# Q, K and V made transposed for four batches at a time, their bf16 terms kept in DRAM, and the two score halves of the attention run back to back

**Profile.** How to read it: one execution, slowest core, us unless ns; L and a number is a source line. 1 busy time by engine, 2 the same in 40 slices (tenths; PEclk the granted TensorE clock), 3 DMA queues, 4 the chain that set the end, 5 groups by cost and what they waited for, 6 DMA issues and landing times. The chain is left out here.

```text
span 809.0 us, 17194 instructions
## 1 busy us (share of the span) xinstructions
PE 709.5 (88%) x5631; PEld 633.6 (78%) x5631; DVE 603.2 (75%) x1216; ACT 532.6 (66%) x1062; POOL 481.5 (60%) x857
## 2 busy tenths in 40 slices
PE   3799999999859999999999436999997999999696
PEld 3799999999846667776765235998887999899695
DVE  3688778878658888888886584887775878687484
ACT  4777777777456767776775114777685778686482
POOL 3365665665544555555553256677766776676763
PEclk9799999999969999999999656999998999999899
DMA  8555555554000111111111065676665677676420
GB/s 251 165 179 175 167 169 174 180 160 154 1 1 30 41 47 41 46 41 42 41 43 47 26 215 171 215 249 207 197 210 192 186 244 228 221 231 208 133 73 2
DMA packets 62504, 109.24 MB, mean 135 GB/s; under 512 B 9521, under 2 KB 44592, under 8 KB 62416
## 3 DMA queue, kind: packets, MB, share of 16 engines
q1 hardware_dynamic: 54624, 94.55, 36.8%
q0 software_dynamic: 6976, 13.30, 5.2%
q10 hardware_dynamic: 816, 0.30, 0.1%
HBM read 98.92 MB, written 14.42 MB: 140 GB/s over the span
## 5 line engine op out<-in xcount | busy, mean ns | idle before, releaser
L128 DVE TENSOR_TENSOR w_lo<-w_in,w_hi 128x512 fp32r<-128x512 f32 x138 | 118.7, 862 | 0.0
L1137 ACT ACTIVATE hidden<-wide,b_cols 128x256 f32<-128x256 f32 x184 | 77.0, 469 | 51.9 <-PE wide L134 51.9
L132 PE MATMUL bank<-w_hi,hidden_hi 128*128 128x256 f32 x368 | 107.9, 293 | 0.0
L132 PE MATMUL wide<-slotT_hi,w_hi 128*128 128x256 f32 x368 | 104.5, 284 | 1.4 <-DVE slotT_lo L128 1.4
L133 PE MATMUL bank<-w_lo,hidden_hi 128*128 128x256 f32 x368 | 105.7, 287 | 0.0
L134 PE MATMUL bank<-w_hi,hidden_lo 128*128 128x256 f32 x368 | 105.5, 287 | 0.0
L133 PE MATMUL wide<-slotT_lo,w_hi 128*128 128x256 f32 x368 | 104.4, 284 | 0.0
L134 PE MATMUL wide<-slotT_hi,w_lo 128*128 128x256 f32 x368 | 104.2, 283 | 0.0
L377 ACT ACTIVATE dots_hi<-wide,inv_norm 128x384 fp32r<-128x384 f32 x96 | 55.9, 582 | 51.6 <-PE wide L134 49.9
L1040 POOL DMA_INDIRECT out<-finished,scatter_ids x46 | 55.7, 1211 | 50.5 <-POOL scatter_ids L1037 34.4
L1017 POOL DMA_INDIRECT normed<-normed_rows,gather_ids x46 | 63.3, 1377 | 35.5 <-POOL gather_ids L1028 35.5
(11 more groups left out here) (201 smaller groups left out, 2155.3 us busy)
## 6 DMA issues: line engine op xcount, KB each, us to landing
w_in<-in_L_ffn_W SPq DMA_DIRECT2D x46, 1024.0 KB, 5.6
xT_in<-in_xT SPq DMA_DIRECT2D x32, 512.0 KB, 3.6
xin<-in_x SPq DMA_DIRECT2D x32, 512.0 KB, 3.5
residual_rows<-row SPq DMA_DIRECT2D x32, 128.0 KB, 1.7
normed_rows<-row SPq DMA_DIRECT2D x32, 128.0 KB, 1.7
b_rows<-in_L_ffn_b SPq DMA_DIRECT2D x23, 128.0 KB, 4.9
hb_all<-in_tok_wT SPq DMA_DIRECT2D x4, 256.0 KB, 6.6
qT<-max_T SPq DMA_DIRECT2D x64, 4.0 KB, 1.7
```

Of the source, the lines that this page charges most:

```text
L128: return nc.vector.tensor_tensor(dst, src, hi_part.bitcast(fp32), ALU.subtract)
L132: nc.tensor.matmul(acc, a_hi, b_hi, start=first, stop=False)
L1137: last = nc.scalar.activation(hidden[:, c, :], wide[:, p, (c % 2) * SLOT_TOKENS:(c % 2 + 1) * SLOT_TOKENS], ACT.Silu, bias=b1_cols[k][:, c ...
```

**Timings so far.**

| what | value |
|---|---|
| median of 3 runs | 810.59 us (805.86 to 814.69) |
| profiled execution, its own time / its span | 810.71 us / 809.0 us |
| TensorE, VectorE, ScalarE, GpSimd busy in the span | 88%, 75%, 66%, 60% |
| 100 to 250 us (mostly the first part): PE, DVE, ACT, POOL busy | 137.6, 113.2, 99.4, 84.8 us of 150 |
| 280 to 360 us (attention): PE, DVE, ACT, POOL busy | 78.2, 69.7, 57.0, 47.5 us of 80 |
| granted TensorE clock in these two stretches | 0.95, 1.00 |
| score-maxima instructions (two in a batch) between 300 and 420 us | 37 |
| first part: mean of a GpSimd subtract or add of 128x256, of an ACT copy of 128x384, of a DVE residual of 128x384 | 0.74, 0.58, 0.61 us |
| first part: mean of a matmul with 256, 288, 384 columns | 0.28, 0.296, 0.335 us |

**Computes.**

```python
h = token_mix(x)                                   # x: [32, 4, 128, 256] -> h: [32, 128, 256]
xn = layernorm(h)
Q = (xn @ Wq + bq).reshape(b, s, 16, 16)           # 16 heads of 16
K = xn @ Wk + bk                                   # [b, s, 16], shared by the heads
V = xn @ Wv + bv
scores = einsum('bqhd,bkd->bhqk', Q, K) / sqrt(16)
context = einsum('bhqk,bkd->bqhd', softmax(scores), V)
h = h + context.reshape(b, s, 256) @ Wo + bo
h = h + top1_experts(layernorm(h))
```

**Modification.** Q, K and V are computed transposed: weights are the stationary operand, four batches (512 tokens) the moving one, in three tiles of 128 output rows (K and V share the first, Q fills the other two). Each tile is cut into its three bf16 terms by ScalarE, VectorE and GpSimd, and the terms are stored in DRAM; V alone is transposed back by TensorE. In the attention, the rows that hold Q and K (`qT`, `kT`) are loaded from DRAM, for four batches at a time, in place of the casts, the TensorE transposes and the copies. The attention's steps are reordered: on PE both transposed halves run back to back, then both score halves; ACT runs both exponentials back to back, and DVE both maxima. The values, their way back and the output product get PSUM banks of their own. The row maxima are sent by one transfer from ACT's queue. The squares of the first part are written over their input.

```diff
+    q_terms = nc.dram_tensor("q_terms", [GROUPS2, 3, TILES - 1, P, GW], bf16, kind="Internal").ap()
+    k_terms = nc.dram_tensor("k_terms", [GROUPS2, 3, DK, GW], bf16, kind="Internal").ap()
...
-        qkv_w = sbf("qkv_w", [P, KC, QKV])
-        qkv_w_hi, qkv_w_lo = sbf("qkv_w_hi", [P, KC, QKV], fp32r), sbf("qkv_w_lo", [P, KC, QKV], fp32r)
-        qkv_bias = sbf("qkv_bias", [P, QKV])
...
-        square = [sb1(f"square{k}", [P, NV, F]) for k in range(2)]
...
-        xnT_hi = [sb1(f"xnT_hi{k}", [P, KC, P], fp32r) for k in range(2)]
-        xnT_lo = [sb1(f"xnT_lo{k}", [P, KC, P], fp32r) for k in range(2)]
+        xnT_hi = [sb1(f"xnT_hi{k}", [P, KC, GW], fp32r) for k in range(2)]
+        xnT_lo = [sb1(f"xnT_lo{k}", [P, KC, GW], fp32r) for k in range(2)]
+        qkv_w_hi, qkv_w_lo = sb1("qkv_w_hi", [P, KC, TILES * P], fp32r), sb1("qkv_w_lo", [P, KC, TILES * P], fp32r)
+        rest = [sb1(f"rest{k}", [P, GW]) for k in range(2)]
+        terms = [sb1(f"terms{k}", [P, 3, GW], bf16) for k in range(TILES)]
+        vT = sb1("vT", [DK, GW])
...
+        xnT_ps, qkv_ps = bank[0], [bank[1], wide[:, 3, :]]
+
+
+        def tile_at(t):
+            g, n = divmod(t - GROUP - 1, GROUP)
+            return (g, n) if 0 <= g < GROUPS2 and t >= GROUP + 1 else None
...
+                def store_terms(g, n):
+                    i = TILES * g + n
+                    sp.wait_ge(low_done, i + 1)
+                    if n == 0:
+                        sp.dma_start(k_terms[g].rearrange("a d t -> d a t"), terms[n][K_ROWS, :, :]).then_inc(terms_stored[n], 16)
+                    else:
+                        sp.dma_start(q_terms[g, :, n - 1].rearrange("a p t -> p a t"), terms[n][:, :, :]).then_inc(terms_stored[n], 16)
+
+                for b in range(2, B + GROUP + 5):
                     if b < B:
                         load_x(b)
                         load_xT(b)
+                    if (at := tile_at(b - 3)) and at[1] < TILES:
+                        store_terms(*at)
+                for n in range(TILES):
+                    sp.wait_ge(terms_stored[n], 16 * GROUPS2)
...
+                def terms_low(g, n):
+                    i = TILES * g + n
+                    gp.wait_ge(mid_done, i + 1)
+                    gp.tensor_tensor(terms[n][:, 2, :], rest[i % 2][:, :], terms[n][:, 1, :],
+                                     ALU.subtract).then_inc(low_done, 1)
...
-                def qkv(b):
-                    k = b % 2
-                    pe.wait_ge(xnT_lo_done, b + 1)
-                    wait(pe, qkv_stored, b)
-                    pe.wait_ge(qkv_w_split, 1)
+                def qkv_tile(g, n):
+                    i, k = TILES * g + n, g % 2
+                    if n == 0:
+                        pe.wait_ge(xnT_lo_done, GROUP * (g + 1))
+                        pe.wait_ge(qkv_w_split, 1)
+                    if n == 1:
+                        wait(pe, v_done, g)
+                    else:
+                        wait(pe, rest_done, i - (1 if n == 0 else TILES - 2))
+                        wait(pe, vT_done, g + (1 if n else 0))
                     for c in range(KC):
-                        last = split_products(qkv_ps[:, 0:QKV], xnT_hi[k][:, c, :], xnT_lo[k][:, c, :],
-                                              qkv_w_hi[:, c, :], qkv_w_lo[:, c, :], c == 0, c == KC - 1)
+                        cols = slice(n * P, (n + 1) * P)
+                        last = split_products(qkv_ps[n % 2][:, 0:GW], qkv_w_hi[:, c, cols], qkv_w_lo[:, c, cols],
+                                              xnT_hi[k][:, c, :], xnT_lo[k][:, c, :], c == 0, c == KC - 1)
                     last.then_inc(qkv_ready, 1)
 
+                def v_transposes(g):
+                    pe.wait_ge(vT_done, g + 1)
+                    pe.wait_ge(rest_done, TILES * g + 2)
+                    for j in range(GROUP):
+                        last = nc.tensor.transpose(qkv_ps[1][:, j * DK:(j + 1) * DK], vT[:, j * P:(j + 1) * P],
+                                                   ident[0:DK, 0:DK])
+                    last.then_inc(v_back, 1)
+
                 pe.wait_ge(gp_setup, 9)
-                for t in range(B + 2):
-                    if 0 <= t - 2:
+                for t in range(B + GROUP + 1):
+                    if 0 <= t - 2 < B:
                         xn_transposes(t - 2)
                     if 0 <= t - 1 < B:
                         mix(t - 1)
                     if t < B:
                         dots(t)
                         from_base(t)
-                    if 0 <= t - 2:
-                        qkv(t - 2)
+                    if at := tile_at(t):
+                        if at[1] < TILES:
+                            qkv_tile(*at)
+                        else:
+                            v_transposes(at[0])
...
+                def terms_high(g, n):
+                    i = TILES * g + n
+                    act.wait_ge(qkv_ready, i + 1)
+                    if g > 0:
+                        act.wait_ge(terms_stored[n], 16 * g)
+                    act.wait_ge(const_done, 16 * CONSTS)
+                    if n == 0:
+                        wait(act, v_back, g)
+                        nc.scalar.activation(vT[:, :], qkv_ps[0][V_ROWS, 0:GW], ACT.Identity,
+                                             bias=qkv_bias[V_ROWS, 0:1]).then_inc(vT_done, 1)
+                    nc.scalar.activation(terms[n][:, 0, :], qkv_ps[n % 2][:, 0:GW], ACT.Identity,
+                                         bias=qkv_bias[:, n:n + 1]).then_inc(high_done, 1)
...
+                def terms_rest(g, n):
+                    i = TILES * g + n
+                    dve.wait_ge(high_done, i + 1)
+                    wait(dve, low_done, i - 1)
+                    nc.vector.scalar_tensor_tensor(out=rest[i % 2][:, :], in0=qkv_ps[n % 2][:, 0:GW], scalar=qkv_bias[:, n:n + 1],
+                                                   in1=terms[n][:, 0, :], op0=ALU.add, op1=ALU.subtract).then_inc(rest_done, 1)
+                    dve.wait_ge(rest_done, i + 1)
+                    nc.vector.tensor_copy(terms[n][:, 1, :], rest[i % 2][:, :]).then_inc(mid_done, 1)
+
+                def v_copy(g):
+                    dve.wait_ge(v_back, g + 1)
+                    nc.vector.tensor_copy(v_all[:, g * GROUP:(g + 1) * GROUP, 0:DK],
+                                          qkv_ps[1][:, 0:GROUP * DK].rearrange("p (j d) -> p j d", d=DK)).then_inc(v_done, 1)
...
-        q_parts = sb2("q_parts", [P, HEADS, TERMS, DK], bf16)
-        k_parts = sb2("k_parts", [P, TERMS, DK], bf16)
-        q_rest = sb2("q_rest", [P, HEADS, DK])
-        k_rest = sb2("k_rest", [P, DK])
-        v_one = sb2("v_one", [P, 32])
-        def sb4(name, shape, dt):
-            return [part2.enter_context(nc.sbuf_tensor(f"{name}{k}", shape, dt)) for k in range(4)]
-        qT = sb4("qT", [SROWS + MPARTS, HEADS, P], bf16)
-        kT = sb4("kT", [SROWS + MPARTS, P], bf16)
+        Q_TERM, K_TERM = (0, 0, 0, 1, 1, 2), (2, 0, 1, 0, 1, 0)
+        qT = sb2("qT", [SROWS + MPARTS, HEADS, GW], bf16)
+        kT = sb2("kT", [SROWS + MPARTS, GW], bf16)
...
+        pv_ps, back_ps, attn_ps, small_ps = bank[0], bank[1], bank[2], bank[3]
...
+                def load_group(g):
+                    k = g % 2
+                    wait(sp, sT_ready[1], GROUP * (g - 1))
+                    for n in range(TERMS):
+                        rows = slice(n * DK, (n + 1) * DK)
+                        sp.dma_start(kT[k][rows, :], k_terms[g, K_TERM[n]]).then_inc(group_loaded[k], 16)
+                        sp.dma_start(qT[k][rows, :, :].rearrange("d (m h) t -> d m (h t)", m=TILES - 1),
+                                     q_terms[g, Q_TERM[n]].rearrange("m (d h) t -> d m (h t)", d=DK)).then_inc(group_loaded[k], 16)
+
+                load_group(0)
+                load_group(1)
+                for t in range(B + LAG2):
+                    if (t + 3) % GROUP == 0 and 2 <= (t + 3) // GROUP < GROUPS2:
+                        load_group((t + 3) // GROUP)
...
-                def q_transposes(half, b, k):
-                    wait(pe, q_ready, b + 1)
-                    wait(pe, qT_copied[half], b)
-                    for n in range(HH):
-                        last = nc.tensor.transpose(q_ps[half][0:SROWS, n, :],
-                                                   q_parts[k][:, half * HH + n, :, :].rearrange("p t d -> p (t d)"), identb[:, :])
-                    last.then_inc(qT_ready, 1)
...
+                for t in range(B + LAG2 + 1):
+                    if 0 <= t - 3 < B:
+                        values_back(t - 3)
+                    if 0 <= t - 2 < B:
+                        scores_T(0, t - 2)
+                        scores_T(1, t - 2)
+                    if 0 <= t - 3 < B:
+                        context_transposes(t - 3)
+                    if 0 <= t - 1 < B:
+                        max_transpose(t - 1)
+                    if t < B:
+                        scores(0, t)
```

(33 more changed lines are left out.)

**Predicted.** TensorE was taken to bound the first part (92% busy) and the attention (98%). From 810.6 us: 3 less for one lag fewer, 7 more for the first part, 13 for the boundary, 1 for a lower clock: 828, 8 in 10 between 806 and 845.

**Outcome.** Run time went up by 18.3%.

The changed kernel takes 957.69 us (median of 4 runs, 956.87 to 959.85); its ratio to the kernel before, 809.45 us in the same comparison, is 1.183 (95% interval 1.176 to 1.190). The whole loss lies in the first two parts. Three marks in the traces divide the span: the start of the last residual add on GpSimd (`hb_all`, the end of the token mixing), of the first score maxima (`neg_max`), and of the last gate logits (the end of the attention). The last column is what the stretch up to that mark lost.

What follows compares the result with a forecast made beforehand.

Steps and rivals of the forecast that it cites:

- the prediction's sum: Whole kernel: 810.6 - 3 + 7 + 13 + 1 = 828 us.
- four batches: First part: 18 products of 512 columns replace 24 of 288, about 1 us more a group on TensorE, 7 us in all.
- a chain: Attention: dependent work from transposed scores to the next ones closes at about 6.5 us, so nearly nothing gained per batch.
- The forecast split of TensorE's step: Attention: in each step TensorE works near 5.2 us and waits 1.3 us.
- one lag fewer: Attention: the new order has one lag fewer, which saves about 3 us.
- The boundary: Between first part and attention: the last group's tiles run alone and terms must load, together 13 us more.
- The work of the last group's tiles: Boundary: products, casts, subtractions and a store with nothing beside them, about 9 us longer than before.
- The load: Boundary: 1.6 MB must land before the first scores, some 9 us, as 1 MB takes 5.6 us.
- The old way: Boundary before the change: about 4.5 us for the old terms, replaced by some 9 us of loading.
- The other side: Attention: waits overlap better, 1.0 us off each of 32 batches, about 797 us; faster by over 1% given 0.16.

**Why the prediction failed: two waits behind transfers that the sum left out.**

**Main cause.** The changed kernel takes 957.7 us in place of 809.9, and some 105 us of these 148 come from two waits behind transfers that the change brought in, which the prediction's sum of 828 us left out. In the first part, the sync engine's program has the store of each tile of terms ahead of later loads of x, and the store waits for GpSimd's last subtraction; with the stores placed two loads later, and nothing else changed, the kernel took 904.75 us, 52.9 less. In the attention, the row maxima go out as a transfer of 8 KB, and when a group of Q and K terms is being loaded this transfer comes too late for the transposed scores; with the maxima not sent and all loads kept, the kernel took 902.99 us, 54.7 less, and without the loads of groups 2 to 7 but with the maxima sent 911.59. With both edits together it took 852.76. The kernels without the maxima's transfer leave out the subtraction of the maxima, so they show a cause and are no way to a usable kernel; no run kept both the maxima and the loads and avoided the wait.

**The first part.** The prediction said that four batches cost about 1 us more on TensorE, 7 us in all, and took TensorE for the only limit there. With the stores late, the first part does end only 11.3 us later than before the change (233.1 in place of 221.8 us); what makes up the 4 beyond the forecast was not followed. But as the change was made it ended 65.4 us later. The failed step is that the new stores were priced at the end of the part only, and not read as instructions in a program that runs in order. The sync engine cannot issue the load of x for a later batch before it has got past the store, and the store's data exist only after ScalarE, VectorE and GpSimd have each done their term. ScalarE, which the prediction had not looked at here, waited 56.2 us in all for x; with the stores late, 1.5 us.

The Trainium skill says on its page "DMA: Bandwidth & Descriptors", in the section "Anatomy of one DMA — SWDGE (gpsimd) path", that the DMA engines do not wait on semaphores and that any such wait happens on the issuing sequencer before dispatch. That section describes transfers issued by GpSimd; for the sync engine's the trace agrees: the store was issued at 101.17 us, 0.03 us after its term was done, and the load behind it at 101.54.

**The attention's undisturbed step.** The prediction laid out a chain: transposed scores, exponentials, scores of the second half, output product, values, copy out of PSUM, transposes back. It closed at about 6.5 us, so that taking away 17 transposes a batch would bring nothing. That was right, link by link: counted from the start of the transposed scores at 384.08 us, the scores of the first half begin after 1.80 us (1.75 forecast), the output product after 3.16 (3.25), the values after 4.39 (4.4), their copy after 5.52 (5.47), and the next transposed scores after 6.65 (6.48). The undisturbed step takes 6.66 us, and 6.58 before the change; the 6.5 came from a count of maxima in a window that cuts a step. The forecast split of TensorE's step, 5.2 us of work and 1.3 of waiting, is not shown: it is listed busy for 5.95 of 6.70 us, in durations that overlap.

With the maxima's transfer out of the way and the stores late, the attention lost 8.9 us, where a gain of 3 had been forecast for one lag fewer. The first five steps took 31.5 us in place of 27.4, at a granted clock of 0.67 in place of 0.96; the 26 steps behind them took 173.2 in place of 171.1; and from the last batch's first maxima to the last logits it took 27.5 in place of 24.6. So no gain from the lag shows.

**What that chain left out.** The row maxima: their transfer is issued on ScalarE's queue about 0.5 us after the maxima of the next batch begin, and they are wanted some 3.7 us later. The prediction did not follow this transfer, nor ask what else moves then; this is its second failed step, a wait that it put at nothing. Before the change, with no groups of terms loaded in the attention, TensorE waited 0.4 us in all for the same rows. Undisturbed, the transfer is in time after the change too. Beside twelve loads of 1.6 MB in sum the scores got it 5.3 us after its issue in one step, and TensorE waited 35.5 us for it over 12 steps. The step then grows by more than the wait, since TensorE runs at 1.2 GHz afterwards (granted clock 0.50 from 399 to 405 us; four matmuls in 1.89 us in place of 1.03). The attention lost 64.6 us in all, about 56 more than the 8.9 that stay when the maxima are not sent. Some 50 of the 56 lie in the 26 steps from the sixth batch on: 222.9 us in the changed kernel, 173.1 without the maxima's transfer or without the later loads. In these steps TensorE waits 27.9 us for the maxima, and the same 1170 matmuls keep it busy for 180.2 us in place of 154.9, at a mean granted clock of 0.85 in place of 1.00. So the wait and the lower clock have about equal parts. That the lower clock comes of the waits is read from their order in the timeline, and from both being gone together; no run changed one without the other.

The Trainium skill states on the page "DMA: Bandwidth & Descriptors", section "Issuing engines are not separate DMA queues", that transfers started by different engines run on the same 16 DMA engines and interleave. The runs fit this: the loads came from the sync engine's queue and the maxima from ScalarE's, and either one taken away brought the 6.66 us step back.

**The boundary.** Between the first part's end and the first maxima 13 us more had been forecast; it cost 20.4. The work of the last group's tiles was sized well: from the last residual add to the first load it took 14.7 us (287.2 to 301.9), and before the change 5.6 us to the first cast of Q; 9 us more, as said. The load was mis-sized: 9 us had been taken from a 1 MB load of weights in 5.6 us. From the first issue of the loads to the first maxima 17.8 us passed, and 12 pieces of 256 KB each took 12.2 us to landing in the median. The loads of two groups, 3.2 MB, were issued one behind the other here, and moved at 124 GB/s (300 to 320 us); no run tells what the first group's 1.6 MB would have taken alone. The old way from the first cast to the first maxima took 6.4 us, where about 4.5 had been taken.

**The other side.** The way to a faster kernel that the prediction named, the whole 1.0 us of transposes off each step, did not come about in any run: where the maxima caused no waits, the 26 steps from the sixth batch on took 6.66 us each on average, and 6.58 before the change.

**What to carry to other kernels.**

Read a transfer that a change adds as an instruction of the program that issues it: whatever it waits for, all later transfers of that queue wait for too, however independent they are; put it where its data are already there. And list every small transfer that lies on the chain of a step, with the slack it has, before putting a burst of large loads beside it; another engine's queue does not keep them apart. When a chain through several engines closes at the old step time, taking work off the busiest of them brings nothing.

**What the runs showed that had not been expected.**

- A small transfer's slack of nearly 4 us was not enough beside loads: 8 KB of maxima were used 3.7 us after their issue without a wait, and 5.3 us after it, behind a wait of 1.5 us, when the issue of loads of 1.6 MB had begun 1 us before theirs.
- A load of 256 KB into 16 partitions in pieces of 8 KB took 8.5 us to landing in the median (4.4 to 20.3), when at least six of them and six of 16 KB were issued one after the other; 1 MB of weights took 5.2 us.
- A wait of 1.5 us on TensorE was followed by work at 1.2 GHz (granted clock 0.50), so that the step lost 2.7 us (9.38 in place of 6.66).
